# Inverse softmax row sums: spread to the heads' rows by plain transposes in place of products with a 0/1 matrix

## What was changed

The inverse is taken from the sums as they lie (tokens on partitions). VectorE copies each inverse 32 times side by side into `inv_wide`, a row of 512 for each tile; TensorE then transposes each block of 128 columns, which gives the 32 equal rows of each head. The turn of the sums, its semaphore, and the 0/1 matrix `head_rows` with its preparation on GpSimd are dropped. The waits change with it: VectorE waits for ScalarE's last exponentials, and TensorE for each tile's copy.

```diff
-        inv_sum = sb("inv_sum", [NU, TT])
-        head_rows = sb("head_rows", [NU, NT * KC, P])
+        inv_sum = sb("inv_sum", [TT, NU])
+        inv_wide = sb("inv_wide", [TT, NT, H * HD])
...
-        sum_tr = steps("sum_tr", 2)
-        inv_ready = steps("inv_ready", 2)
+        inv_ready = steps("inv_ready", 2 * NT)
...
             def spread_sums(b, k):
 
-                pe.wait_ge(inv_ready.sem, inv_ready.at(b, k + 1))
                 for t in range(NT):
+                    pe.wait_ge(inv_ready.sem, inv_ready.at(b, NT * k + t + 1))
                     for c in range(KC):
-                        mm = nc.tensor.matmul(spread_out(k, t)[:, c * TT:(c + 1) * TT], head_rows[:, t * KC + c, :], inv_sum[:],
-                                              start=True, stop=True)
+                        mm = nc.tensor.transpose(spread_out(k, t)[:, c * TT:(c + 1) * TT],
+                                                 inv_wide[:, t, c * P:(c + 1) * P], ident[0:TT, 0:TT])
                     mm.then_inc(inv_spread_done.sem, 1)
-
-            def turn_sums(k):
-
-                nc.tensor.transpose(sums_out(k)[0:NU, 0:TT], row_sums[:, k, :], ident[0:TT, 0:TT]).then_inc(sum_tr.sem, 1)
...
                     cross_weigh(prev, NQ - 1)
-                    turn_sums(1)
...
-                    if s == NQ:
-                        turn_sums(0)
...
             cross_weigh(last, NQ - 1)
-            turn_sums(1)
             spread_sums(last, 1)
...
             def inverses(b, k):
-                dve.wait_ge(sum_tr.sem, sum_tr.at(b, k + 1))
-                nc.vector.reciprocal(inv_sum[:], sums_out(k)[0:NU, 0:TT]).then_inc(inv_ready.sem, 1)
+                rows_ready = (p_ready, cp_ready)[k]
+                dve.wait_ge(rows_ready.sem, rows_ready.at(b, NU))
+                nc.vector.reciprocal(inv_sum[:], row_sums[:, k, :])
+                nc.vector.drain()
+                for t in range(NT):
+                    nc.vector.tensor_copy(inv_wide[:, t, :].rearrange("p (h d) -> p h d", h=H),
+                                          spread(inv_sum[:, t * H:(t + 1) * H], 2, HD)).then_inc(inv_ready.sem, 1)
...
-                nc.gpsimd.memset(head_rows[:], 0.0)
...
-                nc.gpsimd.affine_select(out=head_rows[:].rearrange("r k (g d) -> r k g d", d=HD),
...
```

More of the change, by code:

```diff
@@ L290, in out_rows @@
             return ps_o[HD * i:HD * (i + 1), 0:TT]
-        def sums_out(k):
-            return (bank[0], ps_t[0])[k]
         def spread_out(k, t):
@@ L1250, in masks @@
             def masks():
-                nc.gpsimd.memset(head_rows[:], 0.0)
                 nc.gpsimd.memset(causal[:], 0.0).then_inc(pool_consts, 1)
                 pool.wait_ge(pool_consts, 3)
-                nc.gpsimd.affine_select(out=head_rows[:].rearrange("r k (g d) -> r k g d", d=HD),
-                                        in_=head_rows[:].rearrange("r k (g d) -> r k g d", d=HD),
-                                        compare_op=ALU.not_equal, fill=1.0, base=0,
-                                        pattern=[[-4, NT * KC], [-1, 4], [0, HD]], channel_multiplier=1)
                 nc.gpsimd.affine_select(out=causal[:], in_=causal[:], compare_op=ALU.is_ge, fill=NEG, base=TT,
```

## The program it belongs to

```python
x = x + self_attn(layernorm(x))              # 16 heads, causal softmax over 224 keys
x = x + cross_attn(layernorm(x), ctx_1024)   # 16 heads, softmax over 750 keys
x = x + experts(layernorm(x))                # product keys, top 8 of 8 heads
...
# in both attentions, for each head h of width 32:
att = softmax(scores, axis=-1)               # exp(s - max) / sum(exp(s - max))
out[:, h*32:(h+1)*32] = att @ v[h]
y = out @ w_out + bias
```

## The kernel as it stood

| what | value |
|---|---|
| time, median of 3 runs | 2684.22 us (2683.13 to 2686.18) |
| span of the profiled execution | 2990.8 us |
| TensorE busy with matmuls (PE) | 2804.3 us, 94% of the span |
| VectorE busy (DVE) | 1860.4 us, 62% |
| ScalarE busy (ACT) | 1216.3 us, 41% |
| GpSimd busy (POOL) | 1123.2 us, 38% |
| mean granted TensorE clock over the span | 0.777 |
| last multiply of `outputs`, end of attention, begins | 1657.3 us |

### Its profile

One profiled execution on the slowest core, in us unless ns is written; L12 is line 12 of the kernel. 1 busy time (PEld: TensorE's weight loads), 2 busy tenths in 40 slices (PEclk: granted clock), 3 DMA queues, 4 the chain that ended last, 5 costly groups with the idle time before them and its releaser, 6 DMA issues. The chain is left out here.

```text
span 2990.8 us, 38003 instructions
## 1 busy us (share of the span) xinstructions
PE 2804.3 (94%) x12584; PEld 1391.7 (47%) x12584; DVE 1860.4 (62%) x5434; ACT 1216.3 (41%) x3230; POOL 1123.2 (38%) x1086
## 2 busy tenths in 40 slices
PE   7899999999999999999988879999999999998888
PEld 2456455464564555645646434444444444443222
DVE  2365565564655655646546277787877777777655
ACT  0436256264462552644627123424333333333322
POOL 2121021101211111012100056576767776777775
PEclk7677777777777777777777678888888888888888
DMA  4000100100001001000020079899999999999998
GB/s 160 7 21 1 40 1 7 34 1 19 21 1 40 1 7 34 1 19 22 1 98 4 24 291 360 297 412 363 417 360 412 370 410 369 407 372 393 392 417 359
DMA packets 161362, 520.74 MB, mean 174 GB/s; under 512 B 17168, under 2 KB 27408, under 8 KB 161168
## 3 DMA queue, kind: packets, MB, share of 16 engines
q0 software_dynamic: 129024, 469.82, 40.1%
q1 hardware_dynamic: 30560, 46.98, 4.7%
q10 hardware_dynamic: 1584, 1.52, 0.2%
HBM read 507.71 MB, written 10.55 MB: 173 GB/s over the span
## 5 line engine op out<-in xcount | busy, mean ns | idle before, releaser
L1606 POOL DMA_INDIRECT e_rows<-in_experts,e_idx x896 | 886.5, 989 | 397.4 <-issue 278.3
L1663 PE MATMUL e_ps_out<-e_rows,e_diag 128*128 128x512 f32 x1792 | 943.2, 681 | 73.9 <-ACT e_diag L1930 73.8
L1824 DVE CUSTOM_DVE_ANT_0 e_rows<-e_rows,xn_all 128x512 f32<-128x512 f32 x896 | 569.0, 689 | 261.2 <-DMA e_rows<-in_experts,e_idx 260.8
L1663 PEld LDWEIGHTS e_ps_out<-e_rows,e_diag 128*128 128x128 f32 x1792 | 352.6, 201 | 606.8 <-issue 467.6
L1930 ACT ACTIVATE e_diag<-ident_f,e_weight 128x128 f32<-128x128 f32 x896 | 286.2, 390 | 345.4 <-DVE e_weight L1835 290.1
L992 DVE SCALAR_TENSOR_TENSOR ring<-ps_s,mask 112x750 f32<-112x750 f32 x256 | 233.6, 936 | 249.2 <-PE ps_s L566 203.7
L1178 ACT ACTIVATE ring<-ring,neg_max 112x750 f32<-112x750 f32 x256 | 233.3, 913 | 170.2 <-DVE neg_max L1002 170.2
L577 PEld LDWEIGHTS ps_t<-ident,ring 112*125 112x125 f32 x1536 | 227.4, 216 | 118.1 <-issue 88.3
L577 PE MATMUL ps_t<-ident,ring 112*125 112x112 f32 x1536 | 259.0, 310 | 24.8 <-ACT prob_t L1196 15.4
L1196 ACT COPY prob_t<-ps_t 125x336 f32<-125x336 f32 x512 | 213.5, 439 | 157.8 <-PE ps_t L577 157.5
L1631 PE MATMUL e_ps_q<-xn_t,w_in 128*128 128x448 f32 x496 | 243.9, 626 | 5.8 <-POOL ident_f L1569 5.1
(11 more groups left out here) (192 smaller groups left out, 3030.6 us busy)
## 6 DMA issues: line engine op xcount, KB each, us to landing
e_rows<-in_experts,e_idx POOLq DMA_INDIRECT x896, 6.0
xn_t<-in_ctx_t SPq DMA_DIRECT2D x8, 1500.0 KB, 6.5
w_in<-in_ffn_wq SPq DMA_DIRECT2D x16, 256.0 KB, 5.6
acc<-in_x SPq DMA_DIRECT2D x8, 448.0 KB, 4.9
x_dram<-x SPq DMA_DIRECT2D x8, 448.0 KB, 3.1
acc<-x_dram SPq DMA_DIRECT2D x7, 512.0 KB, 6.9
out<-acc SPq DMA_DIRECT2D x14, 256.0 KB, 5.9
x2n_dram<-ring SPq DMA_DIRECT2D x7, 448.0 KB, 3.3
```

Source lines behind the costliest of these rows:

```text
L1606: pool.indirect_dma_start(rows[:, v % RING, k, :], None, table[:, :], bass.IndirectOffsetOnAxis(ap=idx[:, e:e + 1], axis=0))\
L1663: mm = nc.tensor.matmul(ps_out[t % 2][:], diag[:, HU * (v % ND) + k, :], rows[:, v % RING, k, D:], start=(s == 0 and k == 0), stop=(s == S ...
L1824: last = nc.vector.tensor_tensor_reduce(down, down, xn_all[:, t, :], 1.0, 0.0, ALU.mult, ALU.add, hidden[:, b, k:k + 1])
```

## Measured

Change in run time: -0.76%.

The kernel after takes 2665.12 us (median of 4 runs, 2661.96 to 2672.23) against 2685.2 us before: a ratio of 0.9924 with an interval of 0.9907 to 0.9941, or 16 to 25 us less. Measured again, with other runs of both kernels beside each other, it took 2666.69 us (5 runs) against 2683.9 us (12 runs), a ratio of 0.9930 (0.9905 to 0.9954).

What follows compares the result with a forecast made beforehand. TensorE was taken to bound the attention half. The shorter spread and dropped turn give 12 us (2672 us), a clock kept up 16 us more (2656 us), held somewhat likelier than not; predicted 2661 us, range 2648 to 2676.

Steps and rivals of the forecast that it cites:

- The spread would shrink: TensorE's spread in self and cross attention: 2.48 to 1.2 us; gains about 0.6 and 0.7 us, dropped turn 0.2 us.
- The sum of that, 12 us: Attention half, eight batches: shorter spread and dropped turn gain 1.5 us a batch, 12 us in all, giving 2672 us.
- VectorE's inverse and copies: VectorE before each spread: reciprocal of 32 columns and two copies, at most 2.2 us in all, stay off the path.
- Full transposes for half the time keep the clock up: After each of 16 spreads: clock stays up, about 1.0 us each, 16 us in all; somewhat likelier than not, not everywhere.
- The way to slower: Between spread and projection: TensorE idles about 0.6 us, clock falls twice as long, 2 us a place, 2704 us; slower 0.05.

## Looking back

### Why the prediction was right, and where it was not

The change was forecast to take 2661 us (2648 to 2676) against 2684 us, by two gains: 12 us because TensorE's spread of the inverse sums is shorter, and up to 16 us more because the clock would no longer fall after it, held for somewhat likelier than not. The forecast counts about 11 of the 16. Measured were 2665.12 us against 2685.2 us. **The main cause is the shorter spread on TensorE's path: at full clock a batch takes 162.79 us where it took 164.15 us, 1.36 us less, and with the last batch's share that is about 13 of the 20 us.** The clock accounts for about 4 to 5 us, as an estimate, and not for 16. About 3 us are placed by no run here. Below, "before at full clock" is a profile of the kernel before taken later, with a mean clock of 0.966; a batch's time runs from the spread of one self attention to that of the next, where the clock stayed at 1.00.

- *The spread would shrink from 2.48 to about 1.2 us, 0.6 to 0.7 us of it gained at each place, and 0.2 us from the dropped turn: 1.5 us a batch.* Right. At full clock the spread went from 2.03 us to 0.93 to 0.99 us. The projection begins 0.58 us sooner after the start of the spread in self attention and 0.49 us in cross attention, where 0.7 us was forecast, and with the turn of the sums alone dropped the batch was 0.23 us shorter: 1.30 us of the 1.36 us. The rest of the shorter spread turns into TensorE's wait for the multiply, 0.41 and 0.54 us.
- *The sum of that, 12 us.* Right within what can be read: seven batch times of 1.36 us are 9.5 us, and the last batch adds its own self attention, about 0.6 us, and more at its cross attention, where nothing hides the turn and the reciprocal. There, before at full clock,

```profile
1401.65 0.37 PE L487 MATMUL ps_t<-ident,row_sums 112*32 112x112 f32 x1
1402.06 0.84 DVE L845 RECIPROCAL inv_sum<-ps_t 32x112 f32<-32x112 f32 x1 [8.00 <-PE ps_t L487]
1402.95 3.75 PE L481 MATMUL ps_t<-inv_sum,head_rows 32*128 32x112 f32 x16 [0.94 <-DVE inv_sum L845]
1406.64 5.59 PE L491 MATMUL ps_y<-w_o,act_t 128*112 128x512 f32 x8
```

  it is 4.99 us from the turn to the projection, and after, from the spread to the projection,

```profile
1393.77 1.52 PE L476 MATMUL ps_t<-ident,inv_wide 112*128 112x112 f32 x8
...
1395.66 3.66 PE L482 MATMUL ps_y<-w_o,act_t 128*112 128x512 f32 x8 [0.37 <-DVE act_t L846]
```

  1.89 us: 3.1 us less. Together about 13 us. The clock in these stretches was low, 0.50 before and 0.69 after, so a part of the 3.1 us is the clock's.
- *VectorE's inverse and copies, at most 2.2 us, stay off the path.* Off the path, yes: TensorE never waits for them. But the bound was wrong in cross attention: there the two copies took 2.78 us instead of 0.76 us, 3.2 us with the reciprocal, beside an add on GpSimd.
- *Full transposes for half the time keep the clock up and give 1.0 us more at each of 16 places, 16 us.* This is the step that failed, in its size and not in its direction. It was read from a profile taken at a granted clock of 0.75, where a fall to about 0.5 followed both spreads of a batch. In a profile of the same kernel at full clock, falls followed four of eight spreads in self attention and none of the first seven in cross attention. Nor did they vanish with the change: two of eight stayed, shallower, and in four of seven batches a new fall of about 1.6 us came in the query projection, one wait further on. What came back is about 4 to 5 us by two ways: 4.8 us by the mean clock of all runs (0.9635 before, 0.9653 after), and 4.1 us by the two profiles, as worked out below.
- *The way to slower: TensorE's idle time after the short spread makes the clock fall for longer.* It idled 0.41 to 0.54 us, and the falls right after the spread got shorter. The new fall in the query projection may be a weak form of it; no run here ties it to the idle time.

The two profiles give the account in one sum. From the first spread of self attention to the first product of the experts,

```profile
118.25 2.03 PE L481 MATMUL ps_s<-inv_sum,head_rows 32*128 32x112 f32 x16
1421.89 3.36 PE L1631 MATMUL e_ps_q<-xn_t,w_in 128*128 128x448 f32 x4 [5.05 <-POOL ident_f L1569]
...
1409.19 12.35 PE L1618 MATMUL e_ps_q<-xn_t,w_in 128*128 128x448 f32 x24 [5.26 <-POOL ident_f L1556]
```

it is 1303.64 us before at full clock and, with the first spread at 122.69 us, 1286.50 us after (1286.40 us in a second profile of it): 17.1 us less. Of these, 13.2 us are the terms above. The falls within the seven batches cost 2.2 us less, and the last cross attention's projections, with a granted clock of 1.00 against 0.64 in their first 5.4 us, 1.9 us less; what is left is 0.2 us the other way. That the clock's part is small the timed runs bear out: those with mean clocks of 0.963 to 0.966 have a median of 2683.17 us before (14 runs) and 2666.69 us after (7 runs), so 16.5 us are gained at about equal clock, 3 us more than the terms above place.

Outside that stretch the change leaves the work as it was but for the dropped preparation of the 0/1 matrix, and yet the times differ: the first spread begins at 118.25 us before and at 122.69 us after, with a granted clock of 0.94 and 0.88 up to 118 us. That is not the dropped preparation, for two variants of the kernel before that keep it, with padded products and without the turn, begin at 122.63 and 123.51 us. So single profiles do not settle the last few microseconds, and that the forecast lies about 4 us from the time is in part luck: the clock's term was too large, and about 3 us of gain that no run here places make up for some of it.

That the old spread pulled the clock down is shown: the old 16 products padded from 32 to 128 rows, as long as before (2.04 us), left the clock at 1.00 after all eight spreads of self attention, and the kernel took 2667.03 us against 2685.81 us, with mean clocks of 0.967 to 0.971. That the change itself gains mainly otherwise is shown by the batch times at an unchanged clock. Which batches meet a fall differs from kernel to kernel, and no run here sets it at will. With each transpose issued twice, the batch at full clock is 0.63 us longer and yet the kernel took 2660.87 us, because the clock fell less (mean clocks 0.964 to 0.974 against 0.963 to 0.969).

### What to carry to other kernels

Before a term is read from a trace, compare the granted clock of that trace with the clock of the timed runs; a fall that is regular at one level can be rare at the other. Split a gain on TensorE into the time of one period with the clock undisturbed, which one profile shows to a few hundredths of a microsecond (162.79 and 162.77 us in two profiles of the kernel after), and the mean clock over many runs. Where a short product uses few rows in front of a long one, padding it with zero rows is a cheap thing to try: here it gave, alone, as much as the whole change.

### What the runs showed of the hardware

- The same 16 products, 2.03 or 2.04 us long, were followed by a fall of the granted clock at four of eight places in self attention with 32 rows (means of 0.60 to 0.86 over the 12 us from the start of the spread), and at none of eight with 128 rows of which 96 are zero. A fall cost up to 4.95 us in a batch. In cross attention the same products with 32 rows were followed by none at the first seven places.
- Making the kernel shorter can make it slower by the clock: without the turn of the sums an undisturbed batch was 0.23 us shorter, but falls of 3.4 us after each of the last four spreads of self attention (mean clock 0.956 to 0.961) left it at 2691.59 us against 2683.9 us.
- A copy within SBUF on VectorE can be held up by GpSimd: two copies took 0.76 us in self attention and in the last cross attention, but 2.77 to 2.78 us in the seven cross attentions where a GpSimd add of 2.35 us began 0.2 us ahead of them. The Trainium skill, "SBUF — State Buffer", section "Who interferes with whom", says that a VectorE instruction in a mode that uses two ports, which a copy can enter under conditions, contends with GpSimd for a shared pair of ports, and that whichever issues first has the pair for its whole instruction. This trace agrees with it: the add ran until 244.45 us, and the first of the two copies, begun at 242.29 us, took 2.44 us where the median copy took 0.42 us. That the copies ran in that mode is not shown, and no run here took the add away to prove it.
